# A running sum kept in PSUM beside software-issued gathers, in a two-layer graph network kernel

## The chip, the cores and the metric

The kernel runs on one core of a Trainium2 chip. The metric is the device time of one execution in microseconds (us), lower is better; the median of three runs stands for a kernel. An engine's instruction is named by its line in the kernel, as L1472. TensorE (PE) does matmuls and transposes, VectorE (DVE) and ScalarE (ACT) work on rows, GpSimd (POOL) issues the gathers, SyncE (SP) issues most other transfers. SBUF and PSUM are the two memories beside the engines.

## What is computed

Two layers of message passing over 12500 nodes with 96 features and 400000 edges, sorted by destination:

```python
node_feat = _mlp(x, W_node, ...)            # relu of a product, then batch normalisation over all rows
edge_feat = _mlp(edge_attr, W_edge, ...)
message = _mlp(concatenate([x[row], x[col], edge_feat], axis=1), W_msg, ...)
agg = segment_sum(message, col, ...)
x = _layernorm(x + agg + node_feat)
...
e = relu(concatenate([h[src], h[dst]]) @ Wm1 + bm1) @ Wm2 + bm2
m = segment_sum(e * drop_mask, dst, ...)
x = _layernorm(x + relu(concatenate([h, m]) @ Wu1 + bu1) @ Wu2 + bu2)
```

The batch normalisation of the first layer's messages needs, over all 400000 edges, the sum and the sum of squares of each of the 96 features. The second of these is the running sum that is moved here.

## The kernel before

**Tiling.** The edges are cut into G = 125 groups of 3200. A group has STEPS = 5 steps, a step ST = 5 tiles of 128 edges, so a layer has 625 steps and 3125 tiles. All 128 lanes hold one edge each of a tile.

**Gathers.** For each tile GpSimd issues one indirect transfer (L625) that fetches 128 source rows of 96 floats into the buffer `grows`, by the indices in `idx` (in SBUF). `idx` and `grows` have five slots, one for each step of a group. In the first layer SyncE stores each gathered step to a queue in DRAM (L411) as soon as it has landed, then loads new indices into the slot (L402). So the gathers of the first layer start right after the source rows are projected, run through the projections, the statistics of the edge attributes and the edge loop, and the edge loop reads the queue (L1106, ScalarE's queue, three steps ahead). In the second layer the edge loop reads `grows` itself.

**The first layer's edge loop.** Its functions have the name `layer0_group` on each engine. For step j of group i, n = 5i + j:
- VectorE makes the one-hot matrix of step n + 2 (`make_onehot`, L1434: the comparison of `iota` and `rel`, both in SBUF, 128x640), then, when TensorE's product is there, adds it to the gathered rows (L1483: first input in PSUM, second, `pre`, in SBUF), then adds the squares of step n - 1 to the running sum (`add_squares`, L1472: `acc_sq` and `pre`, both in SBUF). Steps 0 and 1 also take the group's sums (L1463 to L1467) and split the edge attributes of the next group into three bf16 parts (L1375 to L1381). Step 4 copies the window of destination rows (L1441).
- TensorE transposes the one-hot matrix of step n + 1 into bank 7 (`onehot_T`, L754), makes the hidden edge features of that step in banks 4 and 5 (`H0`, L722), the message products of step n in bank 2 or 3 (`P0`, L780 and L784), and the segment sums of step n - 1 in bank 6 (`S0`, L760 and L762). At the end of step 2 it transposes the next group's attributes in nine blocks of 128 columns (`attributes_T`, L714): eight fill bank 0, the ninth lies at the start of bank 1. Before H0 of step 4 it waits until ScalarE has copied them (`eaT_sb`).
- ScalarE applies the relu to the messages of step n - 1 (L1133), copies the transposed one-hot matrix (L1093), applies the relu to the hidden edge features (L1063), and squares the messages (L1138). In step 3 it copies the transposed attributes (L1058 the eight blocks, L1060 the ninth).

The order on each engine is that of the program text; waits on semaphores are written by hand. `attributes_T` is also used in the stage before, which takes the statistics of the edge features. `general_tile` is a path for unsorted inputs that doesn't run here.

Of the kernel before, what the change touches and what calls it, by code (L numbers as in the profile page):

```python
# [11 lines left out]
P = 128  # L12
# [4 lines left out]
def build_gnn(nc, x, src, dst, edge4, factors, W_node, b_node, g_node, beta_node, W_edge, b_edge, g_edge,  # L17
# [59 lines left out]
    with ctx:  # L77
# [94 lines left out]
        flat_b = flat.bitcast(BF16)  # L172

# [458 lines left out]
        def _(pe):  # L632
# [75 lines left out]
            def attributes_T(m):  # L708

                pe.wait_ge(ea_split, m + 1)  # L710
                flat_ea = ea9[:, :, :, :, :].rearrange("p t a b k -> p (t a b k)")
                for q in range(NB):
                    width = min(RB, (TG - q * TR) * RT)
                    last = nc.tensor.transpose(flat_b[0:width, q * P:(q + 1) * P], flat_ea[:, q * RB:q * RB + width], ident_b[:, :])  # L714
                last.then_inc(eaT_done, 1)
# [83 lines left out]
            def layer0_group(i, first, last):  # L799
                for j in range(STEPS):  # L800
                    n = STEPS * i + j
                    onehot_T(s, n + 1, (j + 1) % STEPS, 7)
                    if j == STEPS - 1:
                        pe.wait_ge(eaT_sb, G + i + 2)
                    H0(n + 1, (j + 1) % STEPS)
# [8 lines left out]
                    if j == STEPS - 3:  # L814
                        attributes_T(G + i + 1)
# [4 lines left out]
            def general_tile(k, t):  # L820
# [3 lines left out]
                if k == 0:  # L824

                    await_load(pe, k, t, 2)
                    nc.tensor.transpose(ps[0:KE, 1, 0:P], eas[:, 0, :], ident[:, :]).then_inc(gen_t, 1)
# [140 lines left out]
        def _(act):  # L968
# [86 lines left out]
            def copy_attributes_T(m, b):  # L1055
                act.wait_ge(eaT_done, m + 1)
                whole = (NB - 1) * P
                nc.scalar.copy(eaT[:, b, 0:whole], flat_b[0:RB, 0:whole])  # L1058
                rest = (TG - (NB - 1) * TR) * RT
                nc.scalar.copy(eaT[0:rest, b, whole:], flat_b[0:rest, whole:whole + P]).then_inc(eaT_sb, 1)  # L1060
# [109 lines left out]
            def general_tile(k, t):  # L1170
                if k == 0:
                    act.wait_ge(gen_t, by(T_STEPS, k, t, T_ATTR))
                    nc.scalar.copy(xT[0][0:KE, 0:P], ps[0:KE, 1, 0:P]).then_inc(gen_s, 1)
# [65 lines left out]
        def _(dve):  # L1239
# [67 lines left out]
            nc.vector.memset(acc_sum[:, :], 0.0)  # L1307
            nc.vector.memset(acc_sq[:, :], 0.0).then_inc(we_ready, 1)
# [160 lines left out]
            def add_squares(n, j):  # L1469
                dve.wait_ge(msg_squared, n + 1)  # L1470
                after(dve, msg_added, n)
                nc.vector.tensor_tensor(acc_sq[:, :], acc_sq[:, :], pre[:, j, :], ALU.add).then_inc(msg_added, 1)  # L1472
# [41 lines left out]
            def edges(k):  # L1514
                s = L[k]
                copy_window(s, 0)
# [21 lines left out]
            def general_start(k):  # L1538
                nc.vector.tensor_scalar(tile_col(DUMP), iotap[:, :], float(N), None, ALU.add)
                if k == 0:  # L1540
                    dve.wait_ge(msg_added, STEPS * G)
                    nc.vector.memset(acc_sq[:, :], 0.0)
# [3 lines left out]
            def general_tile(k, t):  # L1546
# [38 lines left out]
                if k == 0:  # L1585
                    own(nc.vector.tensor_tensor(acc_sum[:, :], acc_sum[:, :], hm[:, 0, 0, :], ALU.add))
                    own(nc.vector.tensor_tensor(u, message, message, ALU.mult))
                    own(nc.vector.tensor_tensor(acc_sq[:, 0:C], acc_sq[:, 0:C], u, ALU.add))
# [70 lines left out]
            nc.vector.reduce_sum(part_sums[:, 1, :], acc_sq[:, :].rearrange("p (a c) -> p c a", c=C), AX.X).then_inc(sums_wanted, 1)  # L1659
# [32 lines left out]
```

## Time and profile before

| | us |
|---|---|
| runs of the kernel before | 8659.02, 8668.8, 8671.41 |
| their median | 8668.8 |
| span of the profiled execution | 8638.2 |
| GpSimd busy | 6166.1 |
| TensorE busy | 7020.4 |
| VectorE busy | 3541.5 |
| ScalarE busy | 3324.4 |

The median lies 30.6 us above the profiled span, which begins with the first instruction and ends with the last. Busy times are sums of the instructions of an engine; the idle time of an engine counts only where another waits for its result. The time of a gather on GpSimd is that of its issue, not of the transfer. A timeline row gives the start, the duration, the engine, the line, the operation, what is written and read, and in brackets how long the engine had been idle before it.

### The profile page before, as it was taken

To read this page: it belongs to the slowest core of one execution; us is meant where nothing else is said; L and a number is where in the kernel's file an instruction comes from. 1 tells how busy PE (TensorE), PEld (TensorE's weight loads), DVE (VectorE), ACT (ScalarE), POOL (GpSimd) and SP (SyncE) were. 2 spreads that over 40 slices of the span, in tenths; PEclk is the share of its full clock that TensorE was granted. 3 is DMA by queue.
4 is the path that set the end of the run, shared out by engine and by line. 5 is a ranking of instruction groups with operands and counts; after the bars stand their busy time and mean duration, and the time that the engine had idled before them with its cause. 6 is when DMAs were issued, how large, how long until landed. Compare 5 with 4: busy or idle time off the path is not lost.

```text
span 8638.2 us, 193843 instructions
## 1 busy us (share of the span) xinstructions
PE 7020.4 (81%) x67398; PEld 6699.1 (78%) x67398; DVE 3541.5 (41%) x7736; ACT 3324.4 (38%) x5408; POOL 6166.1 (71%) x6268
## 2 busy tenths in 40 slices
PE   6677799999987878777668788878888787787787
PEld 5555699999987777777657788777877777777786
DVE  2789966666643333333432222222222222222223
ACT  2577766666644343333322222222222222222223
POOL 4777777777777777777227777777777777777771
PEclk9999999999987777777669999999899999999987
DMA  4443355555544444444323333333333333333332
GB/s 136 128 109 101 87 144 148 149 150 148 149 127 120 120 120 119 118 117 118 88 82 81 81 80 81 82 82 81 80 81 82 81 80 82 80 82 81 82 81 83
DMA packets 801578, 890.42 MB, mean 103 GB/s; under 512 B 394030, under 2 KB 696542, under 8 KB 801542
## 3 DMA queue, kind: packets, MB, share of 16 engines
q0 software_dynamic: 200000, 307.60, 17.0%
q1 hardware_dynamic: 433140, 388.34, 15.4%
q10 hardware_dynamic: 168402, 194.03, 8.2%
q8 instruction: 20, 0.33, 0.0%
q14 instruction: 16, 0.13, 0.0%
HBM read 679.86 MB, written 209.45 MB: 103 GB/s over the span
## 4 chain that ended last, share of the span: by engine, by line
POOL 63%; issue 24%; DMA 8%; PE 2%; SPq 1%; ACT 1%; DVE 1%; POOLq 1%; ACTq 0%; DVEq 0%
POOL grows L625 63%; DMA grows<-source_rows,idx 2%; DMA idx<-in_src 2%; DMA dest_rows<-v_st 2%; DMA y_ch<-h_rows 1%; DMA xs<-in_x 1%; POOLq L616 0%; DMA gathered_queue<-grows 0%; ACT xs L1194 0%; SPq L411 0%; PE ps L873 0%; SPq L487 0%; PE ps L881 0%; PE ps L663 0%; PE ps L762 0%
## 5 line engine op out<-in xcount | busy, mean ns | idle before, releaser
L625 POOL DMA_INDIRECT grows<-source_rows,idx x6250 | 6163.5, 986 | 2301.4 <-issue 1964.0
L762 PE MATMUL ps<-hm,onehot 128*128 128x97 f32 (+1 forms) x12500 | 1792.6, 295 | 357.3 <-ACT hm L1133 357.2
L762 PEld LDWEIGHTS ps<-hm,onehot 128*128 128x128 f32 x12500 | 1655.3, 209 | 379.6 <-ACT hm L1133 379.3
L871 PE MATMUL ps<-onehotT,win 128*96 128x128 bf16 x9375 | 1137.7, 235 | 771.6 <-DMA grows<-source_rows,idx 756.6
L871 PEld LDWEIGHTS ps<-onehotT,win 128*96 128x96 bf16 x9375 | 964.4, 135 | 847.5 <-issue 393.9
L1500 DVE TENSOR_TENSOR hm<-ps,pre 128x480 f32<-128x480 f32 x625 | 411.2, 658 | 2648.2 <-PE ps L881 2642.0
L873 PE MATMUL ps<-ident,grows 128*96 128x128 f32 x6250 | 1422.1, 313 | 0.0
L1093 ACT COPY onehotT<-ps 128x640 bf16<-128x640 bf16 x1252 | 858.0, 685 | 1260.1 <-PE ps L754 1219.7
L1216 ACT ACTIVATE heT<-ps 96x640 f32<-96x640 f32 x625 | 437.0, 699 | 1914.3 <-PE ps L873 1910.2
L1434 DVE TENSOR_TENSOR onehot<-iota,rel 128x640 f32<-128x640 f32 x1254 | 1033.9, 825 | 302.9 <-PE ps L762 295.8
L1063 ACT ACTIVATE heT<-ps,cols 96x640 f32<-96x640 f32 x1251 | 962.5, 790 | 205.5 <-DVE ea L1381 182.2
L1133 ACT ACTIVATE hm<-pre 128x480 f32<-128x480 f32 x625 | 377.2, 604 | 1452.8 <-issue 852.2
L780 PE MATMUL ps<-wc,heT 97*128 97x96 f32 x6250 | 915.9, 299 | 0.0
L722 PE MATMUL ps<-eaT,we_blk 108*96 108x128 bf16 (+1 forms) x6255 | 788.9, 278 | 105.5 <-ACT heT L1063 93.6
L873 PEld LDWEIGHTS ps<-ident,grows 128*96 128x96 f32 x6250 | 874.2, 183 | 0.0
L780 PEld LDWEIGHTS ps<-wc,heT 97*128 97x128 f32 x6250 | 838.1, 211 | 9.3
L881 PE MATMUL ps<-wm,heT 97*128 97x96 f32 x6250 | 830.0, 283 | 0.0
L881 PEld LDWEIGHTS ps<-wm,heT 97*128 97x128 f32 x6250 | 799.7, 203 | 0.0
L722 PEld LDWEIGHTS ps<-eaT,we_blk 108*96 108x96 bf16 (+1 forms) x6255 | 602.7, 164 | 222.2 <-ACT heT L1063 142.0
L1483 DVE TENSOR_TENSOR pre<-ps,pre 128x480 f32<-128x480 f32 x625 | 408.0, 653 | 741.7 <-PE ps L784 732.9
L1472 DVE TENSOR_TENSOR acc_sq<-acc_sq,pre 128x480 f32<-128x480 f32 x625 | 408.2, 653 | 556.8 <-ACT pre L1138 553.3
L754 PE MATMUL ps<-ident_b,onehot 128*128 128x128 bf16 x6260 | 597.5, 230 | 28.7 <-DVE onehot L1434 27.5
(160 smaller groups left out, 5690.1 us busy)
## 6 DMA issues: line engine op xcount, KB each, us to landing
gathered_queue<-grows SPq DMA_DIRECT2D x625, 240.0 KB
pre<-gathered_queue ACTq DMA_DIRECT2D x625, 240.0 KB
pre<-in_edge_attr SPq DMA_DIRECT2D x625, 240.0 KB
grows<-source_rows,idx POOLq DMA_INDIRECT x6250
idx<-in_src SPq DMA_DIRECT2D x1250, 2.5 KB
eas<-in_edge_attr ACTq DMA_DIRECT2D x251, 50.0 KB
source_rows<-u_st SPq DMA_DIRECT2D x40, 234.4 KB
win_ld<-dest_rows ACTq DMA_DIRECT2D x126, 72.0 KB
```

The lines of the kernel that those rows point to most:

```text
L625: pool.indirect_dma_start(out=grows[:, j, t * C:(t + 1) * C], out_offset=None, in_=srows[k], in_offset=bass.IndirectOffsetOnAxis(ap=idx[:, ...
L722: last = nc.tensor.matmul(in_bank(bank, t), we_blk[0:rows_, r, :], eaT[0:rows_, b, q * P:(q + 1) * P], start=True, stop=True)
L754: last = nc.tensor.transpose(flat_b[:, at:at + P], high[:, t * P:(t + 1) * P], ident_b[:, :])
L762: last = nc.tensor.matmul(ps[:, 6, 0:WIDTH[k]], onehot[:, j, t * P:(t + 1) * P], hm[:, j, t, 0:WIDTH[k]], start=False, stop=(j == STEPS - ...
L780: nc.tensor.matmul(ps[:, 2 + j % 2, t * C:(t + 1) * C], heT[:, j, t * P:(t + 1) * P], wc1[:, :], start=(t == 0), stop=False)
L871: nc.tensor.matmul(o, win[:, m * C:(m + 1) * C], onehotT[:, j, t * P:(t + 1) * P], start=(m == 0), stop=False)
L873: last = nc.tensor.matmul(o, grows[:, j, t * C:(t + 1) * C], ident[:, :], start=False, stop=True)
L881: last = nc.tensor.matmul(ps[:, 7, t * C:(t + 1) * C], heT[:, j, t * P:(t + 1) * P], wm2[:, :], start=True, stop=True)
L1063: return nc.scalar.activation(heT[0:C, j, :], flat[0:C, bank * BANK:bank * BANK + ST * P], ACT.Relu, bias=cols[:, BE:BE + 1])
L1093: nc.scalar.copy(onehotT[:, j, :], flat_b[:, 2 * bank * BANK:2 * bank * BANK + ST * P]).then_inc(s.T_copied, 1)
L1216: nc.scalar.activation(heT[0:C, j, :], flat[0:C, at:at + ST * P], ACT.Relu).then_inc(s.H_relu, 1)
L1434: nc.vector.tensor_tensor(onehot[:, j, :].rearrange("p (t w) -> p t w", w=P), iota[:, :].unsqueeze(1).to_broadcast([P, ST, P]), rel[:, bas ...
```

## The change

The running sum of squares moves from the SBUF buffer `acc_sq` to the first 480 columns of PSUM bank 1 (`sq_ps`). It is cleared at the start of the first layer's edges on VectorE, and the final reduction reads it there. As bank 1 is then taken for the whole loop, the ninth block of the transposed attributes goes to bank 7, behind the 640 columns of the transposed one-hot matrix. TensorE's transposes into bank 7 and ScalarE's copies out of it have to take turns, so two waits change: `attributes_T` moves from the end of step 2 to the start of step 3 with a wait for the copy of the one-hot matrix, and the wait for `eaT_sb` in step 4 comes ahead of `onehot_T`, not behind it. The path for unsorted inputs uses bank 5 in place of bank 1.

```diff
+        sq_ps = ps[:, 1, 0:STC]
+        NW = TG // TR
+        LAST_ROWS = (TG - NW * TR) * RT
+        last_at = 2 * 7 * BANK + ST * P
...
-                for q in range(NB):
-                    width = min(RB, (TG - q * TR) * RT)
-                    last = nc.tensor.transpose(flat_b[0:width, q * P:(q + 1) * P], flat_ea[:, q * RB:q * RB + width], ident_b[:, :])
-                last.then_inc(eaT_done, 1)
+                for q in range(NW):
+                    nc.tensor.transpose(flat_b[0:RB, q * P:(q + 1) * P], flat_ea[:, q * RB:(q + 1) * RB], ident_b[:, :])
+                nc.tensor.transpose(flat_b[0:LAST_ROWS, last_at:last_at + P], flat_ea[:, NW * RB:], ident_b[:, :]).then_inc(eaT_done, 1)
...
                 for j in range(STEPS):
                     n = STEPS * i + j
-                    onehot_T(s, n + 1, (j + 1) % STEPS, 7)
+                    if j == STEPS - 2:
+                        pe.wait_ge(s.T_copied, n + 1)
+                        attributes_T(G + i + 1)
                     if j == STEPS - 1:
                         pe.wait_ge(eaT_sb, G + i + 2)
+                    onehot_T(s, n + 1, (j + 1) % STEPS, 7)
                     H0(n + 1, (j + 1) % STEPS)
...
-                    if j == STEPS - 3:
-                        attributes_T(G + i + 1)
...
-                whole = (NB - 1) * P
-                nc.scalar.copy(eaT[:, b, 0:whole], flat_b[0:RB, 0:whole])
-                rest = (TG - (NB - 1) * TR) * RT
-                nc.scalar.copy(eaT[0:rest, b, whole:], flat_b[0:rest, whole:whole + P]).then_inc(eaT_sb, 1)
+                nc.scalar.copy(eaT[:, b, 0:NW * P], flat_b[0:RB, 0:NW * P])
+                nc.scalar.copy(eaT[0:LAST_ROWS, b, NW * P:], flat_b[0:LAST_ROWS, last_at:last_at + P]).then_inc(eaT_sb, 1)
...
-            nc.vector.memset(acc_sum[:, :], 0.0)
-            nc.vector.memset(acc_sq[:, :], 0.0).then_inc(we_ready, 1)
+            nc.vector.memset(acc_sum[:, :], 0.0).then_inc(we_ready, 1)
...
-                nc.vector.tensor_tensor(acc_sq[:, :], acc_sq[:, :], pre[:, j, :], ALU.add).then_inc(msg_added, 1)
+                nc.vector.tensor_tensor(sq_ps, sq_ps, pre[:, j, :], ALU.add).then_inc(msg_added, 1)
...
                 s = L[k]
+                if k == 0:
+                    link(nc.vector.memset(sq_ps, 0.0))
                 copy_window(s, 0)
...
-            nc.vector.reduce_sum(part_sums[:, 1, :], acc_sq[:, :].rearrange("p (a c) -> p c a", c=C), AX.X).then_inc(sums_wanted, 1)
+            nc.vector.reduce_sum(part_sums[:, 1, :], sq_ps.rearrange("p (a c) -> p c a", c=C), AX.X).then_inc(sums_wanted, 1)
```

## Rows read from the trace of the kernel before

**Rows 1.** The page: busy time of each engine, chain that ended last.
```profile
PE 7020.4 (81%) x67398; PEld 6699.1 (78%) x67398; DVE 3541.5 (41%) x7736; ACT 3324.4 (38%) x5408; POOL 6166.1 (71%) x6268
...
POOL 63%; issue 24%; DMA 8%; PE 2%; SPq 1%; ACT 1%; DVE 1%; POOLq 1%; ACTq 0%; DVEq 0%
```

**Rows 2.** Busy time of a stretch: length, PE, PEld, DVE, ACT, POOL; clock, DMA share, GB/s.
```profile
1110.00:2450.00 1340.00, 1337.06 (x16778) 1316.03 (x16778) 877.34 (x1848) 915.29 (x1566) 1034.54 (x1003) 1.00 0.56 148
```

**Rows 3.** Groups by line, GpSimd, 1110 to 2450 and 2450 to 4165 us.
```profile
L625 POOL DMA_INDIRECT grows<-source_rows,idx x1003 | 1035.9, 1033 | 305.8 <-issue 292.6 <-DMA idx<-in_src 13.1
...
L625 POOL DMA_INDIRECT grows<-source_rows,idx x1317 | 1314.8, 998 | 401.4 <-issue 394.7 <-DMA idx<-in_src 6.7
```

**Rows 4.** Timeline of GpSimd, end of the first layer (start, duration): first and last.
```profile
4164.65 0.94 POOL L625 DMA_INDIRECT grows<-source_rows,idx  x1 [0.30 <-issue]
...
4173.39 0.94 POOL L625 DMA_INDIRECT grows<-source_rows,idx  x1 [0.30 <-issue]
```

**Rows 5.** Timeline around 3588 us, VectorE and GpSimd.
```profile
3588.40 0.66 DVE L1472 TENSOR_TENSOR acc_sq<-acc_sq,pre 128x480 f32<-128x480 f32 x1 [3.66 <-ACT pre L1138]
3588.51 1.36 POOL L625 DMA_INDIRECT grows<-source_rows,idx  x1 [0.30 <-issue]
...
3588.97 0.82 DVE L1434 TENSOR_TENSOR onehot<-iota,rel 128x640 f32<-128x640 f32 x1
```

**Rows 6.** Timeline around 3028 and 3030 us, VectorE and GpSimd.
```profile
3027.98 0.95 POOL L625 DMA_INDIRECT grows<-source_rows,idx  x1 [0.30 <-issue]
...
3028.25 0.66 DVE L1472 TENSOR_TENSOR acc_sq<-acc_sq,pre 128x480 f32<-128x480 f32 x1 [1.17 <-ACT pre L1138]
...
3030.04 0.82 DVE L1434 TENSOR_TENSOR onehot<-iota,rel 128x640 f32<-128x640 f32 x1
3030.48 1.20 POOL L625 DMA_INDIRECT grows<-source_rows,idx  x1 [0.30 <-issue]
```

**Rows 7.** Timeline around 3002 us.
```profile
3001.84 0.60 ACT L1133 ACTIVATE hm<-pre 128x480 f32<-128x480 f32 x1 [3.91 <-DMA gathered_queue<-grows]
3002.10 0.66 DVE L1483 TENSOR_TENSOR pre<-ps,pre 128x480 f32<-128x480 f32 x1 [1.03 <-PE ps L784]
3002.20 0.94 POOL L625 DMA_INDIRECT grows<-source_rows,idx  x1 [0.30 <-issue]
...
3002.50 1.19 PEld L762 LDWEIGHTS ps<-hm,onehot 128*128 128x128 f32 x10 [0.58 <-ACT hm L1133]
```

**Rows 8.** Groups by line, VectorE, whole span.
```profile
L1472 DVE TENSOR_TENSOR acc_sq<-acc_sq,pre 128x480 f32<-128x480 f32 x625 | 408.2, 653 | 556.8 <-ACT pre L1138 553.3 <-issue 3.4
L1483 DVE TENSOR_TENSOR pre<-ps,pre 128x480 f32<-128x480 f32 x625 | 408.0, 653 | 741.7 <-PE ps L784 732.9 <-issue 8.8
```

**Rows 9.** L1434, 2450 to 4165 us (groups by line); first and last held gathers (timeline).
```profile
L1434 DVE TENSOR_TENSOR onehot<-iota,rel 128x640 f32<-128x640 f32 x264 | 216.6, 821 | 0.0
...
2457.39 1.23 POOL L625 DMA_INDIRECT grows<-source_rows,idx  x1 [0.30 <-issue]
...
2509.62 1.39 POOL L625 DMA_INDIRECT grows<-source_rows,idx  x1 [0.30 <-issue]
...
4158.93 1.43 POOL L625 DMA_INDIRECT grows<-source_rows,idx  x1 [0.30 <-issue]
...
4163.16 1.18 POOL L625 DMA_INDIRECT grows<-source_rows,idx  x1 [0.30 <-issue]
```

**Rows 10.** Timeline around 1310 us, ScalarE and TensorE.
```profile
1310.66 0.26 ACT L1060 COPY eaT<-ps 36x128 bf16<-36x128 bf16 x1
...
1310.90 0.38 PEld L754 LDWEIGHTS ps<-ident_b,onehot 128*128 128x128 bf16 x5
```

**Rows 11.** Gathers of 24 groups (1800.83 to 2250.35 us); one window copy and the gather behind.
```profile
L625 POOL DMA_INDIRECT grows<-source_rows,idx x336: 940/947/1443, 1800.9 to 2248.8; - x168
...
2250.02 0.23 DVE L1441 COPY win<-win_ld 128x288 bf16<-128x288 bf16 x1 [0.77 <-PE ps L784]
...
2250.37 0.95 POOL L625 DMA_INDIRECT grows<-source_rows,idx  x1 [0.30 <-issue]
```

More of the change, by code:

```diff
@@ L826, in general_tile @@
                     await_load(pe, k, t, 2)
-                    nc.tensor.transpose(ps[0:KE, 1, 0:P], eas[:, 0, :], ident[:, :]).then_inc(gen_t, 1)
+                    nc.tensor.transpose(ps[0:KE, 5, 0:P], eas[:, 0, :], ident[:, :]).then_inc(gen_t, 1)
                     pe.wait_ge(gen_s, by(S_STEPS, k, t, S_ATTR))
@@ L1172, in general_tile @@
                     act.wait_ge(gen_t, by(T_STEPS, k, t, T_ATTR))
-                    nc.scalar.copy(xT[0][0:KE, 0:P], ps[0:KE, 1, 0:P]).then_inc(gen_s, 1)
+                    nc.scalar.copy(xT[0][0:KE, 0:P], ps[0:KE, 5, 0:P]).then_inc(gen_s, 1)
                     act.wait_ge(gen_t, by(T_STEPS, k, t, T_HIDDEN))
@@ L1541, in general_start @@
                     dve.wait_ge(msg_added, STEPS * G)
-                    nc.vector.memset(acc_sq[:, :], 0.0)
+                    nc.vector.memset(sq_ps, 0.0)
                     nc.vector.memset(acc_sum[:, :], 0.0)
@@ L1587, in general_tile @@
                     own(nc.vector.tensor_tensor(u, message, message, ALU.mult))
-                    own(nc.vector.tensor_tensor(acc_sq[:, 0:C], acc_sq[:, 0:C], u, ALU.add))
+                    own(nc.vector.tensor_tensor(sq_ps[:, 0:C], sq_ps[:, 0:C], u, ALU.add))
                 dve.wait_ge(gen_t, by(T_STEPS, k, t, T_STEPS[k]))
```

## Prediction

> **What bounds the kernel now.** First the page: GpSimd has the second-largest busy time, 6166.1 us of a span of 8638.2, and the chain of waits that ended last is 63% its gather instruction and 24% "issue" [rows 1]. So the reader should ask what sets the pace of the 6250 gathers, not what the other engines do. Second, the busy times by stretches, cut where the work changes: up to 1110 us the first layer's gathers run beside projections and edge statistics; from 1110 to 2450 (stage A) the edge loop of the first layer works off the queue of gathered rows; from 2450 to 4165 (stage B) it has caught up and goes at the gathers' pace; from 4455 the second layer. TensorE is busy 1337.1 of stage A's 1340 us, but GpSimd issues on through it [rows 2]. Third, the gathers: 1003 in stage A average 1033 ns, 1317 in stage B 998 ns, with 305.8 and 401.4 us between them, so 0.305 us after each [rows 3]. GpSimd does not rest, and whatever shortens a gather instruction of the first layer shortens the kernel. At the end of stage B, where VectorE has only one L1483 to do, the last eight gathers take 0.94 us each and start every 1.25 us [rows 4]. This also shows that the loop of store, index load and gather can follow at that pace.
>
> The time of the 2320 gathers of stages A and B beyond 0.944 us each (the median of the row of stage B) is (1035.9 - 947) + (1314.8 - 1243) = 89 + 72 us [rows 3]. I went through the timeline and gave every long gather to the VectorE instruction whose end it waited for. The pattern is exact: a gather that starts at 3588.51, 0.11 us into the squares' addition L1472 (3588.40 to 3589.06), takes 1.36 us; one that starts at 3030.48 inside the one-hot comparison L1434 (3030.04 to 3030.86) takes 1.20 us. In both the excess is the time left of the VectorE instruction less 0.12 to 0.14 us [rows 5, 6]. A gather that was already under way when L1472 began (27.98 against 28.25) takes 0.95 us: only the beginning of a gather is held [rows 6]. And a gather that starts 0.10 us into L1483, which adds PSUM to SBUF, takes 0.94 us [rows 7]; of the 244 that start 0.05 to 0.53 us into an L1483 in the two stages, none takes over 0.97. L1483 has the same shape and duration as L1472 (653 ns both) and differs in where its first input lies [rows 8].
>
> **Part 1: the running sum in PSUM.** After the change L1472 reads one input from PSUM, one from SBUF, and writes PSUM. Its nearest row is L1483. Of the holds that I gave to L1472, 86 lie in stage B, the first at 2509.62 (1.39 us), the last at 4163.16 (1.18 us), and add up to 26.4 us; in stage A it is a handful and 0.7 us, none of them in the locked pattern below [rows 9]. The count can be checked by a ratio: holds need a start within about 0.48 us of the instruction's 0.65 (it must have begun by 0.05 us, and its last 0.12 holds nobody); starts come every 1.25 us; so 0.48/1.25 x half of 0.48 x 264 instructions = 24 us, as if starts fell at random. The first term of the sum is 26.4 + 0.7 = 27.1 us.
>
> Is it given back? L1434 mostly begins 0.57 us behind the start of L1472 (3588.40, 3588.97) [rows 5] and holds a start within 0.05 to 0.70 us of its own, so from 0.62 to 1.27 us behind L1472's. A gather no longer held by L1472 started 0.05 to 0.53 us behind it, so the next starts 1.25 us later, at 1.30 us or later: it falls behind L1434's window. In the same step nothing is given back. In later steps it is a new draw; L1434 costs 42.7 us on 264 instructions in stage B (153 holds, the first at 2457.39, the last at 4158.93) [rows 9], 0.162 us each, and by the ratio used above 0.65/1.25 x 0.325 = 0.169. So the draw is at random now, and I take it to stay so: 0.
>
> The Trainium skill has a rule that speaks against this. "SBUF — State Buffer", Who interferes with whom, says that a tensor_tensor with two SBUF inputs takes only the read half of an interface shared with GpSimd, while descriptor generation is inferred to need the write half; by that a gather's descriptors would not be held and this change would bring nothing. The same section says such an instruction does contend with a GpSimd instruction that reads SBUF, and blocks it wholly until its end. The trace agrees with the second: the beginning of a gather is held, its later part never.
>
> What else the addition could do: its duration. Between the row of L1483, 653 ns, which reads PSUM, and one and a half times that as an outer bound for a write that no row shows, I take 653, the nearest. VectorE is busy 877 of stage A's 1340 us [rows 2] and less in stage B, and the gathers wait for no result of it; 0.33 us more on each of 625 would hide there. If it didn't, VectorE's lateness would still be made good by the queue. Cost 0. The clearing of the sum moves to the start of the edge loop, off the gathers' path, and the one final reduction reads PSUM: 0.
>
> **Part 2: the ninth block in bank 7.** The copies L1058 and L1060 keep their shapes and cost the same. The nine transposes keep their place in TensorE's queue, behind S0 of j = 2 and ahead of the transposes of j = 3; the new wait on T_copied in front of them is the one the next instruction had anyway. What moves is the wait for eaT_sb: it now stands ahead of the one-hot transposes L754 of j = 4, not behind them. Queued behind it are L754, H0, P0 and S0, and ScalarE waits for L754. In stage A, L1060 ends at 1310.92 and the weight load of L754 begins at 1310.90 [rows 10]; from a ScalarE end to a TensorE start it takes 0.06 us (3002.44, 3002.50) [rows 7]. So L754 would start 0.08 us later in each group. Ends: 0 (the weight load is hidden under the matmuls before it) and 0.44 (the whole of L754 bare).
>
> That would cost nothing if stage A were only TensorE's matter, as the queue takes it up. But the gathers are locked to the edge loop there: the gather behind the window's copy starts 0.35 us after it at 1800.87 and again, 24 groups later, at 2250.37, and between the two lie 336 gathers, 14 in each 18.73 us [rows 11]. While the lock holds, each gather of the group is held again until the same VectorE instruction ends, and a group that is 0.08 us longer makes 14 gathers 0.08 us longer. Stage A has some 71 groups: 0 to 6 us, by 0.08; I take the middle, 3. The lock also says that L1472's few holds in stage A are worth nothing more.
>
> **Sum.** 27 - 3 = 24 us off 8638.2, so a span of 8614.2. The 30.6 us between the profiled span and the median of 8668.8 stay: 8644.8, say 8645. Behind the gathers the tail is unchanged (last gather 4173.39) [rows 4], and so is the second layer, which has no L1472.
>
> **Rivals.** (1) Given back by a lock. In stage B the gathers could fall in step with the edge loop as in stage A, where L1434 holds 80.7 us on 355 (71 groups of 5), 0.227 us each. 264 x (0.227 - 0.162) = 17 us back: 8662. For it: removing holds makes the cadence more regular. Against: in stage B a step follows a landed transfer, which scatters. (2) The change does not do what it says: the hold comes from something L1472 keeps, its output or its second input. 8669, or 8672 with part 2. Against: L1483 keeps that second input and holds nobody. By the sentence on descriptors of the Trainium skill's page above it would end here. (3) Better: the lock of stage A opens. At random holds of 0.169 x 5 a group would have room for (18.73 - 0.85 - 0.1)/1.25 = 14.2 gathers, not 14; 0.2 x 71 x 1.25 = 17 us more off, 8628. Against: 24 groups without a slip. (4) Slower: the moved wait lays L754 bare. From 27/71 = 0.38 us a group the locked gathers lose more than part 1 gains; at the bound of 0.44 us it is 31 - 27 = +4, 8673, and if ScalarE's copy behind L754 is late by as much again, 62 - 27 = +35, 8704. Against: L1060 already ends as L754 begins [rows 10].
>
> **Chances.** A measurement of this kernel tells about 0.2% (17 us) from no change. Forecast 0.56 (8635 to 8655), rival 1 0.16, rival 2 0.06, rival 3 0.15, rival 4 0.07. Faster by over 0.2% (below 8651.5): most of the forecast and all of rival 3, 0.66. Within: rivals 1 and 2, the forecast's upper edge and the nearer half of rival 4, 0.28. Slower: the other half of rival 4 and drifts, 0.06. The range 8622 to 8672 leaves out rival 4, and the lowest part of rival 3, where the forecast's spread adds to it.
>
> **What would show it.** Right: in stage B gathers that start inside L1472 take 0.94 us, the mean falls from 998 to about 978 ns, the first layer's last gather ends some 24 us earlier, L1434's holds stay at 0.16 us each, L1472 stays at 653 ns. Wrong: gathers still 1.3 us inside L1472 (rival 2); L1434's holds per instruction up to 0.23 (rival 1); other than 14 gathers a group in stage A (rival 3); a group of 18.8 us against 18.73 (part 2's loss), or near 19.2 (rival 4).

## The result, and the profile after

The changed kernel takes 8566.6 us (median of four executions, 8543.7 to 8579.6) against 8663.9 for the kernel before on the same chip: ratio 0.9885, 95% interval 0.9873 to 0.9897, so 97 us or 1.1% less. Forecast were 8645 and a range down to 8622; the gain is four times the 24 us of the sum. The profiled execution took 8543.7, with a span of 8541.9.

The page of the changed kernel, busy times and the chain that ended last [rows 1]:

```profile
PE 6997.7 (82%) x67398; PEld 6668.7 (78%) x67398; DVE 3536.9 (41%) x7736; ACT 3328.3 (39%) x5408; POOL 6079.0 (71%) x6268
...
POOL 63%; issue 24%; DMA 9%; PE 1%; ACT 1%; SPq 1%; DVE 1%; POOLq 1%; ACTq 0%; DVEq 0%
```

GpSimd has lost 87.1 us of busy time with the same 6268 instructions, and the span 96.3: the gain is in the gathers, and the chain is made of the same things. In the changed file the gather is L629, the addition L1473, the one-hot comparison L1435. The groups by line of GpSimd, for stage A (which now ends at 2528), stage B and the second layer [rows 3]:

```profile
L629 POOL DMA_INDIRECT grows<-source_rows,idx x1096 | 1084.1, 989 | 334.1 <-issue 325.2 <-DMA idx<-in_src 8.8
...
L629 POOL DMA_INDIRECT grows<-source_rows,idx x1232 | 1201.6, 975 | 375.6 <-issue 362.5 <-DMA idx<-in_src 13.1
...
L629 POOL DMA_INDIRECT grows<-source_rows,idx x3125 | 3030.2, 970 | 1243.9 <-issue 948.8 <-DMA idx<-in_src 295.1
```

Stage B went from 998 to 975 ns a gather, near the 978 that was forecast. Stage A went from 1033 to 989, where only part 2's loss of 3 us was expected. The idle time after each gather is 0.305 us as before. The addition's holds are gone: of the gathers that start in the first half microsecond of an L1473 in stages A and B none is longer for it, and VectorE's groups, stage B, show its duration [rows 8, 9]:

```profile
L1435 DVE TENSOR_TENSOR onehot<-iota,rel 128x640 f32<-128x640 f32 x247 | 202.2, 819 | 0.0
L1473 DVE TENSOR_TENSOR ps<-ps,pre 128x480 f32<-128x480 f32 x247 | 163.6, 662 | 461.0 <-ACT pre L1140 453.1 <-issue 7.5
```

In this execution the lock of stage A is open: from 1412 us on nearly every group has 15 gathers. The timeline of one group of the changed kernel, VectorE's copy of the window to the next one [rows 11]:

```profile
2202.24 0.23 DVE L1442 COPY win<-win_ld 128x288 bf16<-128x288 bf16 x1 [1.16 <-PE ps L787]
...
2203.44 0.94 POOL L629 DMA_INDIRECT grows<-source_rows,idx  x1 [0.30 <-issue]
...
2207.06 0.67 DVE L1473 TENSOR_TENSOR ps<-ps,pre 128x480 f32<-128x480 f32 x1 [0.66 <-ACT pre L1140]
2207.19 0.94 POOL L629 DMA_INDIRECT grows<-source_rows,idx  x1 [0.30 <-issue]
...
2210.93 1.22 POOL L629 DMA_INDIRECT grows<-source_rows,idx  x1 [0.30 <-issue]
2211.25 0.82 DVE L1435 TENSOR_TENSOR onehot<-iota,rel 128x640 f32<-128x640 f32 x1
...
2221.31 0.94 POOL L629 DMA_INDIRECT grows<-source_rows,idx  x1 [0.30 <-issue]
2221.43 0.23 DVE L1442 COPY win<-win_ld 128x288 bf16<-128x288 bf16 x1 [1.25 <-PE ps L787]
```

Two things are to be seen. Between the window's copies lie 15 gathers, not 14; the one at 2207.19 starts 0.13 us into the addition and takes 0.94 us, where the kernel before would have held it. And the group takes 19.19 us, not 18.73. The reason for the second is in the timeline of step 4 of another group [rows 10]:

```profile
1813.59 0.26 ACT L1062 COPY eaT<-ps 36x128 bf16<-36x128 bf16 x1
...
1814.06 0.29 PEld L757 LDWEIGHTS ps<-ident_b,onehot 128*128 128x128 bf16 x5 [0.54 <-issue]
...
1814.10 0.44 PE L757 MATMUL ps<-ident_b,onehot 128*128 128x128 bf16 x5 [0.40 <-ACT eaT L1062]
```

TensorE stands idle for 0.40 us ahead of the one-hot transposes, waiting for the attributes' copy: that is the moved wait of part 2. It ends 0.21 us after the copy does.

**One sum for all runs.** Take the durations of the gathers in the three stretches from such group lines, and take off 0.944 us for each; call what is left the excess. For example stage A of the changed kernel: 1084.1 - 1096 x 0.944 = 49.5 us. The table has it for every profiled execution, with what is left of the span (us). The last column has the usual length of a group of stage A, and how many groups have 14 and 15 gathers, between copies of the window in the timeline (e1 has six with 13 besides, e9 fourteen).

| kernel | span | stage A | stage B | second layer | span less excess | group, groups of 14 / 15 |
|---|---|---|---|---|---|---|
| before | 8638.2 | 89.1 | 71.6 | 95.5 | 8382 | 18.72; 70 / 0 |
| before, again | 8653.7 | 86.0 | 93.7 | 90.7 | 8383 | 18.72; 69 / 0 |
| changed | 8541.9 | 49.5 | 38.6 | 80.2 | 8374 | 19.19; 16 / 55 |
| changed, again | 8591.2 | 78.6 | 41.1 | 84.8 | 8387 | 18.92; 50 / 19 |
| e1 changed, sum in SBUF | 8641.6 | 97.3 | 74.3 | 86.2 | 8384 | 18.90; 56 / 6 |
| e2 changed, early copy | 8542.7 | 34.5 | 42.6 | 83.6 | 8382 | 18.72; 25 / 48 |
| e3 before, longer group | 8661.7 | 104.1 | 74.5 | 97.1 | 8386 | 18.99; 68 / 0 |
| e4 changed, row in PSUM, layer 2 | 8503.2 | 84.1 | 36.8 | -1.2 | 8384 | 18.92; 54 / 15 |
| e5 squares in PSUM, sum in SBUF | 8558.9 | 37.7 | 43.6 | 89.9 | 8388 | 18.72; 29 / 42 |
| e9 step 0's addition in SBUF | 8635.9 | 73.0 | 75.1 | 107.5 | 8380 | 18.72; 32 / 22 |
| e10 the other four in SBUF | 8614.1 | 76.1 | 50.3 | 108.1 | 8380 | 18.72; 59 / 10 |
| e6 row in PSUM, sum in SBUF | 8439.1 | 49.2 | 7.3 | -1.4 | 8384 | 18.72; 36 / 36 |
| e8 e2 with e4's row | 8454.0 | 24.9 | 45.2 | -1.3 | 8385 | 18.72; 17 / 55 |
| e7 row and sum in PSUM | 8384.4 | 3.1 | 2.9 | -1.2 | 8380 | 18.74; 0 / 76 |

The last but one column is the finding: over a range of 277 us the span is the excess of the gathers plus 8374 to 8388 us. Nothing else that these kernels change reaches the end.

### The profile page after: what moved, and what is told of

Its sections match the earlier page's. It is cut to its first block, busy times and chain, and to the rows that moved or that the text cites. A ratio compares the mean times of both kernels' runs of the same rounds, so it can differ in the third digit from the quotient of the medians.

```text
span 8541.9 us, 193721 instructions
## 1 busy us (share of the span) xinstructions
PE 6997.7 (82%) x67398; PEld 6668.7 (78%) x67398; DVE 3536.9 (41%) x7736; ACT 3328.3 (39%) x5408; POOL 6079.0 (71%) x6268
## 4 chain that ended last, share of the span: by engine, by line
POOL 63%; issue 24%; DMA 9%; PE 1%; ACT 1%; SPq 1%; DVE 1%; POOLq 1%; ACTq 0%; DVEq 0%
POOL grows L629 63%; DMA grows<-source_rows,idx 3%; DMA idx<-in_src 2%; DMA dest_rows<-v_st 2%; DMA gathered_queue<-grows 1%; DMA xs<-in_x 1%; DMA y_ch<-h_rows 1%; SPq L415 0%; POOLq L620 0%; ACT xs L1196 0%; PE ps L667 0%; PE ps L651 0%; PE ps L945 0%; ACT u_st L1196 0%; PE ps L954 0%
## 5 line engine op out<-in xcount | busy, mean ns | idle before, releaser
L629 POOL DMA_INDIRECT grows<-source_rows,idx x6250 | 6076.4, 972 | 2297.9 <-issue 1956.9
L765 PE MATMUL ps<-hm,onehot 128*128 128x97 f32 (+1 forms) x12500 | 1767.9, 292 | 311.1 <-ACT hm L1135 311.0
L765 PEld LDWEIGHTS ps<-hm,onehot 128*128 128x128 f32 x12500 | 1631.4, 206 | 333.5 <-ACT hm L1135 333.4
L1435 DVE TENSOR_TENSOR onehot<-iota,rel 128x640 f32<-128x640 f32 x1254 | 1033.0, 824 | 321.2 <-PE ps L765 307.5
L783 PE MATMUL ps<-wc,heT 97*128 97x96 f32 x6250 | 898.4, 295 | 0.0
L783 PEld LDWEIGHTS ps<-wc,heT 97*128 97x128 f32 x6250 | 820.8, 208 | 9.1
L757 PE MATMUL ps<-ident_b,onehot 128*128 128x128 bf16 x6260 | 590.2, 228 | 85.0 <-ACT eaT L1062 54.3
L1473 DVE TENSOR_TENSOR ps<-ps,pre 128x480 f32<-128x480 f32 x625 | 412.1, 659 | 519.4 <-ACT pre L1140 511.5
```

Source lines behind the costliest of these rows:

```text
L629: pool.indirect_dma_start(out=grows[:, j, t * C:(t + 1) * C], out_offset=None, in_=srows[k], in_offset=bass.IndirectOffsetOnAxis(ap=idx[:, ...
L757: last = nc.tensor.transpose(flat_b[:, at:at + P], high[:, t * P:(t + 1) * P], ident_b[:, :])
L765: last = nc.tensor.matmul(ps[:, 6, 0:WIDTH[k]], onehot[:, j, t * P:(t + 1) * P], hm[:, j, t, 0:WIDTH[k]], start=False, stop=(j == STEPS - ...
L783: nc.tensor.matmul(ps[:, 2 + j % 2, t * C:(t + 1) * C], heT[:, j, t * P:(t + 1) * P], wc1[:, :], start=(t == 0), stop=False)
L1435: nc.vector.tensor_tensor(onehot[:, j, :].rearrange("p (t w) -> p t w", w=P), iota[:, :].unsqueeze(1).to_broadcast([P, ST, P]), rel[:, bas ...
```

## The experiments

The changed kernel differs from the one before in two ways that could have opened the lock. Theory P: the addition in PSUM holds no gather that slips ahead, so it can stay ahead. Theory W: the moved wait makes the group longer, and a fifteenth gather fits in. The first three runs take them apart.

**e1_wait_only: part 2 alone.** The changed kernel with the sum in SBUF again.

```diff
-        sq_ps = ps[:, 1, 0:STC]
+        sq_ps = acc_sq[:, :]
```

> The sum of squares is back in SBUF (its addition has two SBUF inputs again); the ninth block in bank 7 and the moved waits stay. Theory W (the moved wait lengthens a group of stage A from 18.72 to 19.18 us, so that 15 gathers at 1.25 us fit where 14 did, and this alone opens the lock): 15 gathers a group, the one-hot comparison's holds in stage A down from 81 us to 45 to 60, but the addition holds gathers again, 0.10 us each at random, in both stages; time 8590 to 8635. Theory P (the PSUM operand opens the lock by itself, the longer group is a pure loss): 14 gathers a group, each group 0.46 us longer, 71 x 0.46 = 33 us above before: about 8697.

Measured: 8645.4 us against 8656.2, ratio 0.9988 (0.9978 to 0.9997). Stage A stays at 14 gathers in most groups. The timeline shows what happens to gathers that slip ahead there:

```profile
1492.01 0.66 DVE L1473 TENSOR_TENSOR acc_sq<-acc_sq,pre 128x480 f32<-128x480 f32 x1 [0.75 <-ACT pre L1140]
1492.10 1.39 POOL L629 DMA_INDIRECT grows<-source_rows,idx  x1 [0.30 <-issue]
1493.59 0.82 DVE L1435 TENSOR_TENSOR onehot<-iota,rel 128x640 f32<-128x640 f32 x1
1493.79 1.45 POOL L629 DMA_INDIRECT grows<-source_rows,idx  x1 [0.30 <-issue]
1494.90 0.65 DVE L1473 TENSOR_TENSOR acc_sq<-acc_sq,pre 128x480 f32<-128x480 f32 x1
...
1495.47 0.32 DVE L1381 CAST ea<-ea_r 128x300 bf16<-128x300 f32 x1
1495.54 1.05 POOL L629 DMA_INDIRECT grows<-source_rows,idx  x1 [0.30 <-issue]
```

In step 0 the one-hot begins 1.58 us behind the addition. A gather held by the addition (0.45 us) throws the next one into that one-hot (0.51 us). The gather at 1495.54 starts behind the addition and is held by a cast, on which more below. Each of the six groups with 15 gathers is followed by one with 13. So part 2 alone does not open the lock for longer than a group. Both forecasts of the time missed: W's 8590 to 8635, and P's 8697, which took a group to be 0.46 us longer. It is 18.90 us, 0.18 longer, which makes 68 x 0.18 = 12 us; that even these do not show in the times stays open, though stage B and the second layer differ by as much from one execution to the next.

**e2_early_copy: part 1, with the group as short as before.** ScalarE copies the attributes ahead of the square in step 3, so that the moved wait finds them done.

```diff
                     HE(n + 1, (j + 1) % STEPS)
-                    if before:
-                        message_square(m, slot)
                     if j == STEPS - 2:
                         copy_attributes_T(G + i + 1, LB)
+                    if before:
+                        message_square(m, slot)
```

> The changed kernel, with ScalarE copying the transposed attributes before it squares the messages of that step, so that TensorE should not wait for them: a group of stage A should return from 19.18 to about 18.72 us with the sum in PSUM. Theory W: the lock returns at 14 gathers a group with some 80 us of holds by the one-hot comparison in stage A, only stage B keeps its gain of about 27 to 35 us: 8630 to 8645. Theory P: 15 gathers a group or a mix also at 18.72 us, 8560 to 8575.

Measured: 8543.9 us, ratio 0.9869 (0.9852 to 0.9885), and the group is 18.72 us again. One group of its stage A in the timeline:

```profile
2016.51 0.25 DVE L1442 COPY win<-win_ld 128x288 bf16<-128x288 bf16 x1 [0.41 <-PE ps L787]
...
2017.74 0.94 POOL L629 DMA_INDIRECT grows<-source_rows,idx  x1 [0.30 <-issue]
...
2021.42 0.67 DVE L1473 TENSOR_TENSOR ps<-ps,pre 128x480 f32<-128x480 f32 x1 [0.75 <-ACT pre L1140]
2021.48 0.94 POOL L629 DMA_INDIRECT grows<-source_rows,idx  x1 [0.30 <-issue]
...
2032.49 0.67 DVE L1473 TENSOR_TENSOR ps<-ps,pre 128x480 f32<-128x480 f32 x1 [0.21 <-ACT pre L1140]
2032.72 0.94 POOL L629 DMA_INDIRECT grows<-source_rows,idx  x1 [0.30 <-issue]
...
2035.21 0.94 POOL L629 DMA_INDIRECT grows<-source_rows,idx  x1 [0.30 <-issue]
2035.23 0.25 DVE L1442 COPY win<-win_ld 128x288 bf16<-128x288 bf16 x1 [0.41 <-PE ps L787]
```

Fifteen gathers without a hold fill the group exactly: 15 x 1.249 = 18.73 us. Two of them start 0.06 and 0.23 us into an addition. With the sum in SBUF these would be held for 0.49 and 0.32 us (what is left of the addition less 0.12), and 15 would not fit. That is P's mechanism, and a longer group, theory W, is not needed: the lock opens at 18.72 us. The time is 16 us below P's range of 8560 to 8575. Not all holds are gone: stage A keeps 34.5 us, 24 of them by the one-hot.

**e3_pad: a longer group alone.** The kernel before, with the one-hot transposes of step 4 made twice.

```diff
-            def onehot_T(s, n, j, bank):
+            def onehot_T(s, n, j, bank, times=1):
...
-                for t in range(ST):
+                for t in list(range(ST)) * times:
...
-                    onehot_T(s, n + 1, (j + 1) % STEPS, 7)
+                    onehot_T(s, n + 1, (j + 1) % STEPS, 7, 2 if j == STEPS - 1 else 1)
```

> The kernel before, with the five one-hot transposes of step 4 made twice (same result), 0.44 us more of TensorE in each group; nothing else. Theory W: a group of stage A takes about 19.16 us, the lock opens to 15 gathers a group, and the kernel gets faster though it does more work: 8590 to 8635. Theory P: the lock holds at 14, some 31 us slower: about 8695.

Measured: 8666.9 us, ratio 1.0016 (1.0007 to 1.0026). Every group has 14 gathers still, and the 0.27 us by which the group is longer all go into holds: 68 x 0.27 = 18 us forecast by the lock, and stage A's excess is 104.1 against 89.1 and 86.0. A group 0.27 us longer doesn't open the lock. W had asked for 19.16 us, which neither e1 nor e3 reached, so what that length alone would do is not shown. P's 8695 was missed by 28 us: 12 of them because the group grew by 0.27 and not 0.44 us, and 8 because the kernel before took 8656.2 here and not 8663.9; the rest is open.

**e4_iota_l1: the other holder, in the second layer.** The row 0..127 that the one-hots are compared with is copied to bank 1 for layer 2, so that this comparison too has one SBUF input.

```diff
+        iota_ps = ps[:, 1, 0:P]
...
-                                        iota[:, :].unsqueeze(1).to_broadcast([P, ST, P]),
+                                        (iota_ps if s is L1 else iota[:, :]).unsqueeze(1).to_broadcast([P, ST, P]),
...
+                else:
+                    dve.wait_ge(xT_ready, 3 * NCH)
+                    link(nc.vector.tensor_copy(iota_ps, iota[:, :]))
```

> The changed kernel, with the index row that the one-hot comparison reads copied into PSUM bank 1 for the second layer, so that this comparison too has only one SBUF input there. If two SBUF inputs are what holds a gather: the second layer's 81 us of holds (256 of 625 comparisons, 0.13 us each) vanish, gathers 0.944 us throughout, 8485 to 8495. If the hold has another cause in that instruction (its output, its length): 8566. If TensorE or the landing of the rows is next in the second layer, part of the 81 us only.

Measured: 8491.4 us, ratio 0.9805 (0.9788 to 0.9821). Groups by line, second layer, of the kernel before and of e4:

```profile
L625 POOL DMA_INDIRECT grows<-source_rows,idx x3125 | 3045.5, 975 | 1248.6 <-issue 944.9 <-DMA idx<-in_src 303.7
```

```profile
L630 POOL DMA_INDIRECT grows<-source_rows,idx x3125 | 2948.8, 944 | 1246.7 <-issue 949.7 <-DMA idx<-in_src 297.0
```

The rule holds for another instruction in another layer. It gives 97 us against the second layer of the kernel before, and 81 against that of the changed kernel (3030.2). The first layer of e4 runs the same code as the changed kernel and yet has 54 groups of 14, with no hold by an addition and 77 us by the one-hot: there are two regimes.

**r1_before_again and r2_after_again: both kernels once more.**

> The kernel before once more, for a second profiled execution of the same code. In the first, the gathers of the second layer had 88.9 us of excess over 0.944 us each, stage A 87.6 us at 14 gathers in all 70 groups, stage B 70.0 us. If the lock of stage A is a stable state of the code, stage A comes within a few us of 87.6 again; if the second layer's figure is a draw, it lands elsewhere, as in the kernels with the same second layer (73.6 to 105.6 us).

> The changed kernel once more, for a second profiled execution. Its timed runs lay 36 us apart (8543.7 to 8579.6), its first profiled one at the fast end, with 15 gathers in 55 of 74 groups of stage A. If the spread is in stage A's share of groups with 14 gathers (its excess 48.8 us in the first profile), a slower execution has more of them, up to e4's 54 of 69 and 83.5 us; if the spread is in the second layer (73.6 us), stage A repeats and the second layer differs.

Measured: 8655.5 and 8592.9 us. The groups by line of stages A and B, of the kernel before:

```profile
L625 POOL DMA_INDIRECT grows<-source_rows,idx x971 | 1002.6, 1033 | 296.0 <-issue 283.8 <-DMA idx<-in_src 12.2
...
L625 POOL DMA_INDIRECT grows<-source_rows,idx x1360 | 1377.5, 1013 | 414.6 <-issue 404.8 <-DMA idx<-in_src 9.8
```

and of the changed kernel:

```profile
L629 POOL DMA_INDIRECT grows<-source_rows,idx x1003 | 1025.4, 1022 | 305.8 <-issue 293.9 <-DMA idx<-in_src 11.9
...
L629 POOL DMA_INDIRECT grows<-source_rows,idx x1329 | 1295.7, 975 | 405.0 <-issue 397.7 <-DMA idx<-in_src 7.3
```

In the kernel before the lock is the same in both executions (1033 ns and 14 gathers in every group), and stage B is the draw: 998 and 1013 ns, with 26.4 and 40.3 us of holds by the addition. In the changed kernel it is the other way: stage B repeats to the nanosecond, and stage A falls into either regime, 989 or 1022 ns. That makes 29 of the 49 us between the two spans.

**e5_squares_psum: input or output?** From e2: ScalarE writes the new squares to PSUM, and the sum is back in SBUF.

```diff
-        sq_ps = ps[:, 1, 0:STC]
+        sq_ps = acc_sq[:, :]
+        new_sq = ps[:, 1, 0:STC]
...
+                after(act, msg_added, n)
-                nc.scalar.activation(pre[:, j, :].rearrange(...), hm[:, j, :, 0:C], ACT.Square)\
+                nc.scalar.activation(new_sq.rearrange(...), hm[:, j, :, 0:C], ACT.Square)\
...
-                nc.vector.tensor_tensor(sq_ps, sq_ps, pre[:, j, :], ALU.add).then_inc(msg_added, 1)
+                nc.vector.tensor_tensor(sq_ps, sq_ps, new_sq, ALU.add).then_inc(msg_added, 1)
```

> The kernel with the early copy of the attributes, but now it is the new squares that ScalarE writes to PSUM bank 1, and the running sum is back in SBUF: the addition reads one operand from PSUM and one from SBUF and writes SBUF. Theory R, what holds a gather's start is an operation with two inputs in SBUF: no gather is held by the addition, stage A opens as with the sum in PSUM (15 gathers in most groups), 8535 to 8560 us. Rival O, it is the write to SBUF (or the sum's being there) that holds: the addition's holds come back (about 27 us in stage B), stage A stays at 14 gathers a group, 8635 to 8660 us.

Measured: 8556.2 us, ratio 0.9876 (0.9860 to 0.9893). In its timeline:

```profile
2505.79 0.65 DVE L1475 TENSOR_TENSOR acc_sq<-acc_sq,ps 128x480 f32<-128x480 f32 x1 [3.46 <-ACT ps L1142]
2506.00 0.94 POOL L630 DMA_INDIRECT grows<-source_rows,idx  x1 [0.30 <-issue]
```

A sum that is read from and written to SBUF holds nobody as long as the second input comes from PSUM: of the 61 gathers in stage B that start 0.08 to 0.30 us into an L1475 none is held. For this addition two inputs in SBUF are what counts, not the output.

**e9_step0_sbuf and e10_steps1to4_sbuf: which addition keeps the lock?** From e2, with some of the additions in SBUF and both sums added at the end (e10 has `j < STEPS - 1`; the addition of slot 4 is done in step 0).

```diff
+                total = acc_sq[:, :] if j == STEPS - 1 else sq_ps
-                nc.vector.tensor_tensor(sq_ps, sq_ps, pre[:, j, :], ALU.add).then_inc(msg_added, 1)
+                nc.vector.tensor_tensor(total, total, pre[:, j, :], ALU.add).then_inc(msg_added, 1)
```

> The kernel with the early copy and the sum in PSUM, except the addition that is done in step 0 of each group, which goes to a second sum in SBUF (both are added at the end). Theory T, stage A is kept at 14 gathers a group by the addition of step 0 alone, because the next one-hot begins 1.58 us behind it, so that a gather that it holds throws the next one into that one-hot: 14 gathers a group again in most of stage A and 8625 to 8655 us. Rival D, the additions cost only their own holds: step 0 has 10 of stage B's 27 us, nothing else changes, 8550 to 8565 us.

> The complement: the additions of steps 1 to 4 in SBUF, that of step 0 in PSUM. Theory T: stage A opens as with all in PSUM, and only the direct holds of these steps come back (some 17 us in stage B, of the kernel before's record), 8555 to 8575 us. Rival D says the same of stage B and the same time. If any addition in SBUF suffices to keep 14 gathers a group (theory N), 8625 to 8655 us, and then the run with step 0 alone is there too.

Measured: 8634.0 us, ratio 0.9969 (0.9957 to 0.9982), and 8613.2 us, 0.9947 (0.9930 to 0.9963). Step 0 alone brings the time that T and N had said, but its groups scatter (14 of them have 13 gathers, 32 have 14, 22 have 15; 14.2 on average). The other four alone keep 59 of 69 groups at 14, where T had said that the lock would open, and 38 us above T's range. T falls. Theory N is borne out in part: either set costs stage A some 40 us against e2 (73.0 and 76.1, not 34.5), but step 0 alone doesn't keep 14, and e10's time lies 12 us below N's range. Nor is it the lock of before, in which the additions hold next to nothing: here they hold gathers of stage A for 18.1 us (e9) and 32.8 (e10). And 24 us of what both have above e2 lie in the second layer, whose code is the same. e10 also has both kinds of addition side by side, in its timeline:

```profile
1145.59 0.65 DVE L1474 TENSOR_TENSOR acc_sq<-acc_sq,pre 128x480 f32<-128x480 f32 x1
1145.69 1.37 POOL L629 DMA_INDIRECT grows<-source_rows,idx  x1 [0.30 <-issue]
...
1157.93 0.67 DVE L1474 TENSOR_TENSOR ps<-ps,pre 128x480 f32<-128x480 f32 x1 [0.66 <-ACT pre L1140]
1158.09 0.95 POOL L629 DMA_INDIRECT grows<-source_rows,idx  x1 [0.30 <-issue]
```

In stage A 61 gathers start 0.08 to 0.30 us into an addition in SBUF, and all 61 are held; 33 start so into one in PSUM, and none is.

**e6_iota_only, e8_both, e7_best: the holders taken away in turn.** All three have e2's early copy. e6 has the row in PSUM in both layers, and the sum in SBUF. e8 is e2 with e4's row for layer 2. e7 is e8 with the row in PSUM for layer 1 too: there bank 1 has only 32 words left behind the sum, and the 128 values are packed in them as bytes.

```diff
+        iota_words = ps[:, 1, STC:STC + P // 4]
...
-                                        iota[:, :].unsqueeze(1).to_broadcast([P, ST, P]),
+                                        (iota_ps if s is L1 else iota_words.bitcast(U8)).unsqueeze(1).to_broadcast([P, ST, P]),
...
+                    link(nc.vector.tensor_copy(iota_b[:, :], iota[:, :]))
+                    link(nc.vector.tensor_copy(iota_words, iota_b[:, :].bitcast(F32)))
```

> The sum of the squares in SBUF as in the kernel before, but the row 0..127 that the one-hots are compared with is in PSUM bank 1 in both layers, so that the addition is the only operation of the edge loops with two inputs in SBUF. Theory R: nothing is held in a one-hot, in either layer; of the excess over 0.94 us a gather, the 80.5 and 43.1 us of the first layer and the 80 us of the second go, and the addition's own 27 us or somewhat more stay: 8656 less 204 is 8452, so 8440 to 8470 us. Rival L, the addition alone keeps stage A at 14 gathers a group, with holds in it in the place of the one-hot's: 80 us of these stay, 8520 to 8550 us.

> The early copy, the sum in PSUM, and the row 0..127 in PSUM as f32 for the second layer alone, so that the one-hot of the first layer is the only operation with two inputs in SBUF. The sum of the two gains as measured: the early copy's kernel 8544, less the 77.6 us of excess that its second layer's gathers had, 8466 us; 8455 to 8480 us. If the two interact (the layers are one after the other, none is seen why), outside that range.

> The early copy, the sum in PSUM, and the row 0..127 in PSUM as well: as f32 in bank 1 for the second layer, and for the first as bytes in the last 32 words of bank 1, beside the sum. No operation of the edge loops then has two inputs in SBUF. Theory R: every gather takes 0.94 us in both layers; the kernel with only the row in PSUM (8441) has left the addition's own holds, some 20 to 40 us, which go, if TensorE's 18.72 us a group is not what then bounds stage A: 8400 to 8430 us. Rival B, reading bytes from PSUM costs VectorE more than f32 does or is held otherwise: 8440 us or more.

Measured: e6 8440.7 us, ratio 0.9747 (0.9731 to 0.9764), at the low edge of R's range; e8 8458.3, 0.9778 (0.9762 to 0.9794), as the sum of its parts said; e7 8387.6, 0.9691 (0.9675 to 0.9707), 12 us below its range, because e6's stages A and B still had 56 us of excess, not 20 to 40. In e7's timeline a gather starts 0.10 us into a one-hot comparison and takes 0.94 us, and the comparison with bytes takes no longer than before:

```profile
2576.94 0.81 DVE L1439 TENSOR_TENSOR onehot<-ps,rel 128x640 f32<-128x640 uint8 x1
2577.04 0.94 POOL L633 DMA_INDIRECT grows<-source_rows,idx  x1 [0.30 <-issue]
```

e7 is 3.1% ahead of the kernel before and some 2% ahead of the changed one. All 76 full groups of its stage A have 15 gathers, and its four executions lie 5 us apart (the changed kernel's 36). e6 shows that one holder's holds depend on the other: with the one-hot silenced the addition's holds in stage B fall to 5.7 us, from 26.4 and 40.3; in stage A they are 48.3 us, from 0.5, in the one-hot's place. Nor does the addition alone keep 14 gathers a group (36 groups of 14, 36 of 15).

**Two small holders are left in e7,** and one of them is against the simple form of the rule. The expectations say that no operation with two inputs in SBUF remains; but the subtraction L1386 (L1381 in the kernel before), which makes the third part of the edge attributes, has two. It holds what starts in it. So do the casts that make the other parts, and a cast has one input. The timeline of e7:

```profile
2556.73 0.47 DVE L1386 TENSOR_TENSOR ea<-ea_r,ea 128x300 bf16<-128x300 f32 x1
2556.80 1.22 POOL L633 DMA_INDIRECT grows<-source_rows,idx  x1 [0.31 <-issue]
...
2584.46 0.31 DVE L1380 CAST ea<-eas 128x300 bf16<-128x300 f32 x1
2584.53 1.04 POOL L633 DMA_INDIRECT grows<-source_rows,idx  x1 [0.30 <-issue]
```

In stages A and B of the kernel before, 84 gathers start 0.05 us or more into a cast that has over 0.17 us left, and all 84 are held, until 0.13 to 0.15 us before its end. In its locked pattern 69 of the 70 groups of stage A have such a hold, 7.0 us in all, beside 80.9 us by the one-hot. So two inputs in SBUF are enough to hold a gather, and moving one of them to PSUM ends it, for the addition and for the comparison; they are not the only thing that does.

## Why the prediction was wrong

**What bounds the kernel** stood: to within 14 us, the excess of the gathers is all that differs between fourteen executions.

**The rule that L1472 holds what starts in it, and L1483 not,** stood, and rival 2 fell. Part 1's reason was the two SBUF inputs, which e5 and e10 show. The sentence of the Trainium skill, "SBUF — State Buffer", Who interferes with whom, by which the descriptors of a gather would not be held by such an instruction, is not what these runs show: a gather's start takes up to 1.45 us beside it. The other sentence of that section of the Trainium skill, that an instruction with two SBUF inputs contends with a GpSimd instruction that reads SBUF, agrees with them. That the second one is blocked to the end of the first stands in the Trainium skill, "SBUF — State Buffer", SBUF: two separate sides. The trace agrees in part: the hold ends 0.12 us early, and an addition that begins 0.27 us into a gather takes its 0.66 us as always, with the gather at 0.95 [rows 6], so neither keeps the other out once both run.

**"The first term of the sum is 27.1 us"** was right for the one execution it was read from, and mis-sized for the kernel: another has 40.3 us in stage B. Stage B's whole excess falls from 71.6 and 93.7 to 38.6 and 41.1, by 43 us on average.

**"In the same step nothing is given back ... the draw is at random"** is near. L1434 held 0.162 and 0.182 us an instruction in stage B, after the change 0.136 and 0.131: some 260 x 0.038 = 10 us more off, and none given back, so rival 1 didn't come. Together with the 33 us of the addition on average this is the 43 of stage B, where the sum had 27. What it overlooked is step 0, where the one-hot begins not 0.57 but 1.58 us behind the addition, and a hold brings the next (e1's lines).

**"The lock also says that L1472's few holds in stage A are worth nothing more"** is the step that failed. An instruction with 0.7 us of holds in 71 groups looked idle in the pattern. It helped to keep the pattern: with 15 gathers a group some start inside an addition (e2's lines), and while the addition holds, such a group is followed by a shorter one (e1). In the group of 18.72 us the lock is unbroken with the addition in SBUF (70 and 69 groups of 14) and gone with it in PSUM (e2, e5, e8: 34.5, 37.8 and 24.9 us in stage A). It takes the one-hot too: e6 has the addition's holds without it, and half its groups have 15. The holds of the addition that the trace of before shows are few because the lock avoids them. In the changed kernel's own longer group 14 gathers can still last for long rows of groups with no hold by an addition (50 of 69 in its second execution, 54 of 69 in e4). Rival 3 had the outcome, priced at 17 us and 14.2 gathers and given 0.15; measured were 14.8 and 14.3 gathers a group, and stage A's excess fell from 88 on average to 49.5 and 78.6, and to 84.1 in e4, whose first layer is the same. On the average of the three that is 17 us, rival 3's price, but by luck: it is made of one execution that gains 38 us and two that gain 3 to 9. The "24 groups without a slip" spoke for a stable state before the change, and nothing about one without the holder.

**"So L754 would start 0.08 us later"** was mis-sized. It took 0.06 us from ScalarE's end to TensorE's start, from a row of another pair of instructions; this pair has 0.21 (L1062, L757). Measured are 0.40 us of idle time and a group of 19.19 us, near the outer bound of 0.44 and rival 4's first step. Counted by groups, the wait goes with the number of gathers: groups with 15 have 0.32 to 0.36 us of it and take 19.2 us, groups with 14 have 0.03 and take 18.89, in both executions. Rival 4's loss of 0.44 us for each locked group did not come for that reason. Where groups stay at 14, they are 0.17 us longer, and stage A's excess is above that of the kernel before where the sum stays in SBUF too (e1 by 8 to 11 us, e3 by 15 to 18). What it costs in the changed kernel is e2's lead in the times: 8566.6 - 8543.9 = 23 us, or by the ratios, 0.9885 and 0.9869, 14 us, with intervals that overlap.

**The 30.6 us** carried over as time outside the profiled span are not that: time and span of one execution differ by 1.8 us, so the profiled execution was a fast one, and the second one's stage B has 22 us more of excess. They entered both sides of the comparison and explain little of the miss.

**The account.** Averages of the two executions of each kernel: stage A 87.6 to 64.1 us, stage B 82.7 to 39.9, second layer 93.1 to 82.5; 77 us together, of 79.4 in the spans. The medians of the timed executions differ by more, 97 us, in part because the changed kernel's second profiled execution (8592.9) is slower than all four of its timed ones. The second layer's share is not shown to be the change's: its code is the same, and it draws anything from 80 to 108 us in the kernels where its one-hot holds.

**Open** are three points. What decides which of the two regimes stage A of the changed kernel starts in. Why TensorE waits for the attributes' copy in groups with 15 gathers and hardly in those with 14, so that the usual group is 18.90 us in e1 and 19.19 or 18.92 in the changed kernel. And why the second layer of e9 and e10 has 20 us more of holds than the rest.

## What to carry to other kernels

When one engine's instructions set the pace and something holds their starts, add up the excess over their undisturbed duration before anything else: here it was 256 us, of which the change aimed at 27. Look for a property that the large holders share (here two inputs in SBUF) and remove it from the costliest first; a constant operand took only a copy to PSUM and gave the most here. A periodic pattern without slips is a stable state, and what helps to keep it may show almost no cost in the trace: ask what would catch an instruction that slips out of it, and give a wide range to any change that touches that.

## What was not expected of the hardware

- A VectorE addition that reads and writes the same PSUM words takes 659 ns at 128x480, against 653 from and to SBUF.
- Reading 128 bytes from PSUM by broadcast costs the comparison the same 0.81 to 0.83 us as reading f32 from SBUF.
- Fifteen undisturbed gathers (0.944 us, and 0.305 between them) take 18.73 us, as long as TensorE's group of 18.72; with the two large holders gone the two run side by side through stage A without slipping.
- A cast with a single input in SBUF (128x300, f32 to bf16, 0.31 us) holds the start of a gather as an addition with two does: 84 of 84 in stages A and B of the kernel before.
- Four executions of the changed kernel lie 36 us apart and those of e7 5, but those of e2 lie 3 apart with 161 us of holds: what scatters is the regime of stage A and not the holds as such.
